# Layer 0 of a two-layer non-local kernel: y summed out of PSUM by VectorE, scaled by GpSimd, its colour part copied by ScalarE, and the keys' convolution cut into two 64-column strips

**Trace summary.** How to read it: one execution, slowest core, us unless ns; L and a number is a source line. 1 busy time by engine, 2 the same in 40 slices (tenths; PEclk the granted TensorE clock), 3 DMA queues, 4 the chain that set the end, 5 groups by cost and what they waited for, 6 DMA issues and landing times.

```text
span 5180.5 us, 193792 instructions
## 1 busy us (share of the span) xinstructions
PE 4948.6 (96%) x81760; PEld 3327.5 (64%) x81760; DVE 4029.3 (78%) x8157; ACT 3275.3 (63%) x6635; POOL 3518.1 (68%) x3850
## 2 busy tenths in 40 slices
PE   4999999999999978999999999999999999999999
PEld 3677777777777754666666666666666666666665
DVE  2888888888888877777777777778777778777775
ACT  0677676766677654666666666666666666666666
POOL 0444444444444445888888888888888888888888
PEclk9999999999999988999999999999999999999999
DMA  6666666666666631001001001001001000100000
GB/s 129 130 137 136 134 136 131 138 132 135 135 135 135 134 85 48 14 14 50 14 14 48 14 14 50 14 14 48 14 14 42 23 14 12 51 14 14 14 14 16
DMA packets 620413, 331.92 MB, mean 64 GB/s; under 512 B 583995, under 2 KB 585449, under 8 KB 615273
## 3 DMA queue, kind: packets, MB, share of 16 engines
q1 hardware_dynamic: 619561, 319.60, 26.0%
HBM read 211.25 MB, written 108.28 MB: 62 GB/s over the span
## 4 chain that ended last, share of the span: by engine, by line
PE 53%; DVE 5%; issue 4%; POOL 0%; ACT 0%; DMA 0%; SPq 0%; DVEq 0%; POOLq 0%; ACTq 0%
PE o_ps L1159 18%; PE st_ps L1146 10%; PE st_ps L1144 10%; PE mx_ps L1117 7%; DVE part_max L1401 4%; PE mx_ps L1125 2%; PE m_ps L1105 2%; PE m_ps L1140 1%; PE m_ps L1173 1%; PE m_ps L1167 1%; PE m_ps L1174 1%; POOL probs_low L1088 0%; DVE v_f L1442 0%; DMA x_sb<-layer_out 0%; PE mx_ps L1131 0%
## 5 line engine op out<-in xcount | busy, mean ns | idle before, releaser
L1088 POOL TENSOR_TENSOR probs_low<-probs 128x512 f16<-128x512 f32 x2592 | 2655.0, 1048 | 609.0 <-ACT probs L1304 595.3
L1304 ACT ACTIVATE probs<-st_ps 128x512 f32<-128x512 f32 x2592 | 1499.2, 596 | 990.8 <-PE st_ps L1146 979.4
L1401 DVE TENSOR_REDUCE part_max<-mx_ps 128x2 f32<-128x1024 f32 (+1 forms) x1440 | 1541.7, 1114 | 278.3 <-PE mx_ps L1117 266.4
L1159 PEld LDWEIGHTS o_ps<-v_t,probs 128*128 128x128 bf16 x20736 | 1103.5, 98 | 673.4 <-issue 440.0
L1146 PE MATMUL st_ps<-q_hl,k_hi 128*128 128x512 f32 x2592 | 1497.4, 584 | 0.0
L1159 PE MATMUL o_ps<-v_t,probs 128*128 128x65 f16 (+1 forms) x20736 | 1383.2, 195 | 1.9 <-POOL probs_low L1088 1.8
L1159 PE MATMUL o_ps<-v_t,probs_low 128*128 128x65 f16 x10368 | 1048.9, 192 | 0.0
L841 POOL TENSOR_TENSOR probs_low<-probs 128x336 f16<-128x336 f32 x576 | 430.5, 747 | 906.8 <-ACT probs L673 906.8
L1144 PE MATMUL st_ps<-q_mx,k_lo 128*128 128x512 bf16 x2592 | 988.6, 381 | 4.9 <-DVE q_mx L1412 4.7
L1159 PEld LDWEIGHTS o_ps<-v_t,probs_low 128*128 128x128 f16 x10368 | 816.9, 99 | 0.0
L673 ACT ACTIVATE probs<-neg_s,lifted 128x336 f32<-128x336 f32 x576 | 331.4, 575 | 507.6 <-DVE lifted L762 496.7
(11 more groups left out here) (160 smaller groups left out, 7764.1 us busy)
## 6 DMA issues: line engine op xcount, KB each, us to landing
g_far<-layer_g SPq DMA_DIRECT2D x96, 720.0 KB, 5.5
g_near<-layer_g SPq DMA_DIRECT2D x96, 432.0 KB, 4.8
x_rows<-in_x_dram SPq DMA_DIRECT2D x96, 384.0 KB, 3.6
layer_out<-z_row SPq DMA_DIRECT2D x96, 384.0 KB, 4.5
x_sb<-layer_out SPq DMA_DIRECT2D x32, 1152.0 KB, 9.4
out_dram<-res SPq DMA_DIRECT2D x144, 256.0 KB, 2.0
layer_g<-g_parts SPq DMA_DIRECT2D x96, 288.0 KB, 3.3
gr_win<-rgb_fields_padded SPq DMA_DIRECT2D x480, 33.5 KB
```

The costliest lines, as they stand in the source:

```text
L1088: pool.tensor_tensor(probs_low[:, kt % RING_P, :], probs[:, kt % RING_P, :], prob_high(kt), ALU.subtract).then_inc(low_done, 1)
L1159: mm = pe.matmul(out, part[:, q * P:(q + 1) * P], some, start=(kt == 0 and q == 0 and n == 0), stop=(kt == KT - 1 and n == 2), skip_group_ ...
L1304: act.activation(probs[:, kt % RING_P, :], st_ps[:, kt % 2, :], ACT.Exp).then_inc(exp_done, 1)
L1401: dve.tensor_reduce(part_max[:, :].rearrange("p (half q s) -> p half q s", half=2, s=SUBS)[:, :, tile, sub], mx_ps[:, use % MX:use % MX + ...
```

**Starting point.**

- time, median of 3 runs: 5189.43 us
- the profiled execution: time, span: 5182.23 us, 5180.5 us
- granted TensorE clock: 0.988
- busy over the span: PE, PEld: 96%, 64%
- busy over the span: DVE, ACT, POOL: 78%, 63%, 68%

**Reference program.**

```python
g  = neighborhoods(conv1x1(x, g_w, g_b))            # values, 8 frames x 17 taps
th = neighborhoods(conv1x1(x, theta_w, theta_b))    # keys
ph = conv1x1(x, phi_w, phi_b)                       # queries
attn = softmax(einsum('pfc,pck->pfk', ph, th))
y    = einsum('pfk,pkc->pfc', attn, g)
f_r  = relu(a + b) / 17                             # rgb attention, no softmax
y_r  = einsum('pft,pti->pfi', f_r, g_r)
out  = conv1x1(y, W_w, W_b) + conv1x1(y_r, rgb_W_w, rgb_W_b) + x
```

**Change tried.** The three partial sums are added by one reduction straight out of PSUM; GpSimd then multiplies the sum by the reciprocal of the softmax sum, and ScalarE copies the colour part out of PSUM. Value matmuls wait for both readers of the bank. The keys' convolution writes its two halves of frames to partitions 0 to 63 and 64 to 127 of one bank, as one job in the second tile; the queries' convolution takes its two banks in the other order.

```diff
-            def conv_th(h, t, bank):
-                pe.matmul(bank[:, 0:HALF], w_th[:, :], x_rows[:, t % XR, h * HF:(h + 1) * HF, :],
-                          start=True, stop=True).then_inc(th_done, 1)
+            def conv_th(t):
+                for h in range(2):
+                    mm = pe.matmul(mc_ps[h * CI:(h + 1) * CI, 0:HALF], w_th[:, h * CI:(h + 1) * CI],
+                                   x_rows[:, t % XR, h * HF:(h + 1) * HF, :], start=True, stop=True,
+                                   skip_group_check=True)
+                mm.then_inc(th_done, 1)
...
                 if more and ct == 1:
-                    conv_th(0, r + LEAD, mc_ps)
-                if more and ct == 2:
-                    pe.wait_ge(g_summed, r + (LEAD + 1))
-                    conv_th(1, r + LEAD, mb_ps)
+                    pe.wait_ge(b_ready, r * 2 + 2)
+                    pe.wait_ge(q_ready, r * 2 + 2)
+                    conv_th(r + LEAD)
                 if ahead and ct == 3:
                     if more:
-                        pe.wait_ge(th_ready, r * 2 + (2 * LEAD + 1))
+                        pe.wait_ge(g_summed, r + (LEAD + 1))
+                    else:
+                        pe.wait_ge(b_ready, r * 2 + 1)
+                        pe.wait_ge(q_ready, r * 2 + 1)
+                    conv_ph(0, r + 1, mb_ps)
+                if ahead and ct == 4:
+                    if more:
+                        pe.wait_ge(th_ready, r * 2 + (2 * LEAD + 2))
                     else:
                         pe.wait_ge(b_ready, r * 2 + 2)
                         pe.wait_ge(q_ready, r * 2 + 2)
-                    conv_ph(0, r + 1, mc_ps)
-                if ahead and ct == 4:
-                    if more:
-                        pe.wait_ge(th_ready, r * 2 + (2 * LEAD + 2))
-                    conv_ph(1, r + 1, mb_ps)
+                    conv_ph(1, r + 1, mc_ps)
...
                 if n > 0:
-                    pe.wait_ge(y_divided, n)
+                    pe.wait_ge(y_summed, n)
+                    pe.wait_ge(rgb_taken, n)
...
+            def take_rgb(n):
+                act.wait_ge(y_summed, n + 1)
+                act.copy(y_sb[:, n % TILES, 0, :], y_ps[:, GP * CI:(GP + 1) * CI]).then_inc(rgb_taken, 1)
...
                     if n >= 2:
                         take_t(n - 2)
+                    if n >= 3:
+                        take_rgb(n - 3)
...
-            def take_th(h, t, bank):
-                dve.wait_ge(th_done, t * 2 + h + 1)
+            def take_th(h, t):
+                half = slice(h * CI, (h + 1) * CI)
+                dve.wait_ge(th_done, t + 1)
                 dve.tensor_scalar(th[0:CI, t % TH, 3:3 + WIDTH, h * HF:(h + 1) * HF],
-                                  bank[0:CI, 0:HALF].rearrange("p (f c) -> p c f", f=HF), B_TH[0:CI], None,
+                                  mc_ps[half, 0:HALF].rearrange("p (f c) -> p c f", f=HF), B_TH[half], None,
...
-            def divide(n):
-
-                ct = n % TILES
+            def sum_y(n):
+
                 dve.wait_ge(exp_done, n + 1)
-                dve.reciprocal(factor[:, ct, 0:GP], sums[:, ct:ct + 1].broadcast_to([P, GP])).then_inc(inverted, 1)
-                dve.wait_ge(inverted, n + 1)
+                if n >= 2:
+                    dve.wait_ge(y_ready, n - 1)
+                dve.reciprocal(inverse[:, n % 2:n % 2 + 1], sums[:, n % TILES:n % TILES + 1]).then_inc(inverted, 1)
                 dve.wait_ge(pv_done, n + 1)
-                dve.tensor_tensor(y_sb[:, ct, 0:GP + 1, :], y_ps[:, 0:(GP + 1) * CI].rearrange("p (a k) -> p a k", k=CI),
-                                  factor[:, ct, :].rearrange("p (a o) -> p a o", o=1).broadcast_to([P, GP + 1, CI]),
-                                  ALU.mult).then_inc(y_divided, 1)
-                dve.wait_ge(y_divided, n + 1)
-                dve.tensor_reduce(y_sb[:, ct, GP + 1, :], y_sb[:, ct, 0:GP, :].rearrange("p a k -> p k a"),
-                                  AX.X, ALU.add).then_inc(y_ready, 1)
+                dve.tensor_reduce(y_sum[:, n % 2, :], y_ps[:, 0:GP * CI].rearrange("p (a k) -> p k a", k=CI),
+                                  AX.X, ALU.add).then_inc(y_summed, 1)
...
+            def scale_y(n):
+
+                r, ct = divmod(n, TILES)
+                pool.wait_ge(inverted, n + 1)
+                pool.wait_ge(y_summed, n + 1)
+                if r > 0:
+                    pool.wait_ge(yt_done, r * 2 - 1 + ct // 3)
+                pool.tensor_tensor(y_sb[:, ct, 1, :], y_sum[:, n % 2, :],
+                                   inverse[:, n % 2:n % 2 + 1].broadcast_to([P, CI]), ALU.mult).then_inc(y_ready, 1)
...
                     rgb_weights(ct, n)
+                    if n >= 3:
+                        scale_y(n - 3)
```

More of the change, by code:

```diff
@@ L224, in layer0 @@
         sums = sb("sums", [P, TILES])
-        factor = sb("factor", [P, TILES, GP + 1])
+        inverse = sb("inverse", [P, 2])
+        y_sum = sb("y_sum", [P, 2, CI])
         f_relu = sb("f_relu", [RK, 2, P])
@@ L231, in layer0 @@
         ident16f = sb("ident16f", [P, P], F16)
-        y_sb = sb("y_sb0", [P, TILES, GP + 2, CI])
+        y_sb = sb("y_sb0", [P, TILES, 2, CI])
         y_t = sb("y_t0", [P, 3 * P])
@@ L280, in layer0 @@
         inverted = sem("inverted0")
-        y_divided = sem("y_divided")
+        y_summed = sem("y_summed")
+        rgb_taken = sem("rgb_taken")
         y_ready = sem("y_ready0")
@@ L422, in start_g @@
             def start_g(r):
-                pe.wait_ge(b_ready, r * 2 + 2)
-                pe.wait_ge(q_ready, r * 2 + 2)
+                pe.wait_ge(b_ready, r * 2 + 1)
+                pe.wait_ge(q_ready, r * 2 + 1)
                 pe.wait_ge(x_loaded[(r + LEAD) % XR], times(r + LEAD, XR))
@@ L439, in _ @@
                 if t > 0:
-                    pe.wait_ge(th_ready, 2 * t - 1)
-                conv_th(0, t, mc_ps)
-                if t > 0:
                     pe.wait_ge(th_ready, 2 * t)
-                conv_th(1, t, ma_ps)
-            pe.wait_ge(th_ready, 2 * LEAD - 1)
-            conv_ph(0, 0, mc_ps)
+                conv_th(t)
             pe.wait_ge(g_summed, LEAD)
-            conv_ph(1, 0, mb_ps)
+            conv_ph(0, 0, mb_ps)
+            pe.wait_ge(th_ready, 2 * LEAD)
+            conv_ph(1, 0, mc_ps)
             start_g(0)
@@ L495, in turn_y @@
                     mm = pe.transpose(ma_ps[:, n * P:(n + 1) * P],
-                                      y_sb[:, 3 * h + n, GP:GP + 2, :].rearrange("p a k -> p (a k)"), ident[:, :])
+                                      y_sb[:, 3 * h + n, :, :].rearrange("p a k -> p (a k)"), ident[:, :])
                 mm.then_inc(yt_done, 1)
@@ L511, in job_y @@
                     pe.wait_ge(y_ready, r * TILES - 3)
+                    pe.wait_ge(rgb_taken, r * TILES - 3)
                     turn_y(0)
@@ L518, in job_y @@
                     pe.wait_ge(y_ready, r * TILES)
+                    pe.wait_ge(rgb_taken, r * TILES)
                     turn_y(1)
@@ L657, in _ @@
                 cut_rest(t)
-            for h, bank in enumerate((mc_ps, mb_ps)):
+            for h, bank in enumerate((mb_ps, mc_ps)):
                 take_b(h, 0, bank)
@@ L699, in _ @@
                     if ct in (3, 4) and r + 1 < HEIGHT:
-                        take_b(ct - 3, r + 1, (mc_ps, mb_ps)[ct - 3])
-            for n in (HEIGHT * TILES - 2, HEIGHT * TILES - 1):
-                take_t(n)
+                        take_b(ct - 3, r + 1, (mb_ps, mc_ps)[ct - 3])
+            n = HEIGHT * TILES
+            take_rgb(n - 3)
+            for m in (n - 2, n - 1):
+                take_t(m)
+                take_rgb(m)
             for h in range(2):
@@ L709, in _ @@
             dve.memset(g_near[:, :, :, :], 0.0).then_inc(zeroed, 1)
-            dve.memset(factor[:, :, :], 1.0).then_inc(zeroed, 1)
             dve.wait_ge(consts, 16 * NCONST)
             dve.tensor_tensor(B_OUT, B_OUT, B_OUT_R, ALU.add).then_inc(w_ready, 1)
-            dve.wait_ge(zeroed, 3)
+            dve.wait_ge(zeroed, 2)
             dve.wait_ge(th_zeroed, 2)
             dve.wait_ge(w_ready, 8)
-            def take_th(h, t, bank):
-                dve.wait_ge(th_done, t * 2 + h + 1)
+            def take_th(h, t):
+                half = slice(h * CI, (h + 1) * CI)
+                dve.wait_ge(th_done, t + 1)
                 dve.tensor_scalar(th[0:CI, t % TH, 3:3 + WIDTH, h * HF:(h + 1) * HF],
-                                  bank[0:CI, 0:HALF].rearrange("p (f c) -> p c f", f=HF), B_TH[0:CI], None,
+                                  mc_ps[half, 0:HALF].rearrange("p (f c) -> p c f", f=HF), B_TH[half], None,
                                   ALU.add).then_inc(th_ready, 1)
@@ L746, in _ @@
                 take_g(t)
-                take_th(0, t, mc_ps)
-                take_th(1, t, ma_ps)
+                for h in range(2):
+                    take_th(h, t)
                 take_g_low(t)
-            for h, bank in enumerate((mc_ps, mb_ps)):
```

(12 more changed lines are left out.)

**Effect.** Run time went up by 1.1%.

| | before | after |
|---|---|---|
| time, median of 4 runs each | 5190.81 us (5188.64 to 5194.94) | 5249.30 us (5239.24 to 5253.93) |
| ratio, 95% interval | 1 | 1.0107 (1.0093 to 1.0121) |
| the profiled execution: time, span | 5182.23 us, 5180.5 us | 5247.66 us, 5245.9 us |
| granted TensorE clock | 0.988 | 0.991 |
| busy from 200 to 1700 us: PE | 1466.3 us | 1384.2 us |

What follows compares the result with a forecast made beforehand. Layer 0 was taken as bound by TensorE's in-order stream and a nearly equal ScalarE chain; about 0.22 us (second tile) and 0.13 us (fourth), summed as 0.33 us times 92 rows, gave 30 us slower, 5218 us, range 5160 to 5245.

Steps and rivals of the forecast that it cites:

- the stream ties with ScalarE's chain in the third tile: Third tile: value weights load 0.06 us behind ACT's copy, so the half convolution (0.86 us) leaving there becomes a wait.
- the colour copy costs about 0.22 us in the second tile: Second tile: value matmuls also wait for ACT's 64-column copy, estimated 0.2 to 0.25 us behind the copy before it.
- 0.13 us net in the fourth tile's value matmuls: Fourth tile: the colour copy delays the value matmuls by 0.22 us, less some 0.08 us of slack.
- nothing elsewhere: Other tiles of a row: no added time, since they carry more TensorE work than the chain.
- two strips side by side take 0.84 us off the row: Keys' convolution: two strips of 64 columns packed into one tile run side by side, taking 0.84 us per row off TensorE's stream.
- VectorE's relief is off the path: Every tile: DVE loses a multiply of 424 ns, which is off the path.
- The prediction's other way out: Freed DVE masks earlier, chain 0.4 us shorter in one tile per row, about 5150 us; faster by over 0.2%: chance 0.2.

**Why the prediction had the direction and missed the size.**

The prediction was a slowdown of 30 us, 5218 us with a range of 5160 to 5245. Measured were 58 us, 5249.3 us, outside the range. The direction held, and so did the step that the freed time turns into a wait; what the colour copy costs was priced at less than a third in the fourth tile, and came right by luck in the second. The sum itself is slightly off: 0.22 and 0.13 us make 0.35 and not 0.33 us a row, and 30 us on 5189 make 5219, which moves the forecast by less than 4 us.

The main cause: in the fourth tile of a row the value matmuls come 3.70 us behind the third tile's scores, where they came 3.25 us behind before. The 0.70 us that the keys' convolution gave up in the third tile lie in just that stretch, so they turned into waiting, with 0.45 us on top. What the value matmuls wait for is ScalarE's copy of the colour part, which ends 0.11 us behind the copy of the probabilities. The wait for it was put ahead of three others in TensorE's stream, and these run only after it; written so that they run before it, the matmuls came at 3.28 us, 0.41 us earlier. With y changed and the convolution left alone the kernel was 0.81% slower, with the convolution changed and y left alone 0.21%, with both 1.07%.

- The step that the stream ties with ScalarE's chain in the third tile, so that what leaves it there turns into a wait: right. With the pair of strips alone, 0.70 us left the third tile and 0.62 us came back in the fourth. With the pair issued in the third tile and not in the second, the second lost 0.79 us, the third and fourth together nothing, and the kernel was 0.15% faster than the kernel before and not 1.07% slower.
- The step that the colour copy costs about 0.22 us in the second tile: the number is right by luck. The value matmuls came 0.20 us later there, and with the copy on VectorE these 0.20 us were gone. But with the waits in another order and the copy left where it was, 0.09 of them went too, so the copy itself cost 0.11 us and a wait instruction behind it 0.09. The copy is recorded with 0.205 us, but its record starts before that of the copy ahead of it ends, and it ends only 0.108 us behind it in the median of 80 rows. Nor do the two durations that the estimate was taken from, 473 ns for 384 columns and 386 for 128, give 0.2 to 0.25 us: a line through them gives 0.36 us for 64 columns.
- The step of 0.13 us net in the fourth tile's value matmuls: this term failed. It measured 0.45 us. The prediction added only the copy's own duration to the chain. But the fourth tile is the one where the value matmuls of a new row also wait for transfers, and there the wait for the copy stood first of four wait instructions. In one row's trace the three behind it took 0.32 us after it, which the stream had hidden as long as the last open wait was on the weight load itself. With the waits written in another order the matmuls came 0.41 us earlier in the median of 80 rows, and the term would have been 0.03 us, as the copy adds 0.11 us and the slack was 0.07.
- The step of nothing elsewhere: right for the first, fifth and sixth tile, which kept their lengths within 0.01 us, but it left out the second tile's convolution (next point). It also missed a second wait beside the first. GpSimd scales y behind its two older jobs in each tile; in the third tile it ended 4.9 us behind the scores, and the turning of y in the fourth came right behind it. In the changed kernel this added nothing that can be told from the late value matmuls, but with the waits put in another order alone the fourth tile stayed at 4.12 us, and the row fell by only 0.10 us; with the scaling moved ahead as well the tile fell to 3.67 us and the row by 0.54 us, and with both edits the kernel was 0.21% above the kernel before.
- The step that two strips side by side take 0.84 us off the row: too large. They ran side by side, but 0.70 us left the third tile, and the second grew by 0.15 us: the matmul block ahead of the pair grew from 0.70 to 0.79 us, as the pair's weights loaded late, and the pair took 0.80 us where one full-width convolution took 0.74. The prediction put these 0.15 us at nothing. The Trainium skill ("TensorEngine Tiling (Array Packing)", Key Properties) says that a change of tiling mode drains TensorE; the trace agrees in its direction, with these 0.15 us, though no run took the change of mode away by itself.
- The step that VectorE's relief is off the path: right. It was busy for 0.35 us less per tile and no value matmul came earlier for it. The prediction's other way out, a chain that is 0.4 us shorter as VectorE masks earlier, came in part and bought nothing: in the second tile the copy of the probabilities ended 3.12 us behind the scores and not 3.31, but the third tile's value matmuls, which need it, had not waited for it before; in the third tile, where it counts, it ended 3.12 us behind them in both kernels.

Summed up for a row: 0.20 us by the copy and the wait behind it and 0.15 by the pair in the second tile, 0.45 in the third and fourth by the late value matmuls, and some 0.04 behind them, together the 0.83 us from 18.11 to 18.94. By kind, the wait instructions make 0.50 us of it, the copy itself 0.15 and the pair 0.15; but in the fourth tile GpSimd's scaling alone keeps nearly the whole of the same time, so the two have to go together. In 92 rows the 0.83 us are 77 us; the profiled layer 0 lost 66.9 us, as the deviations of single tiles from their medians, longer and shorter ones taken together, came to 11 us less than before. What makes them was not tried; the waits name only "issue" for most.

**What to carry to other kernels.**

Work taken off the busiest engine is worth something only in a stage where no chain of another engine ends at the same moment; here taking half of a convolution out of the third tile, where TensorE then waited for ScalarE, bought nothing, and moving the pair of strips out of the second tile, where TensorE waits for nothing behind it, into the third took the time from 1.07% above the kernel before to 0.15% below it. When a single buffer gets a second reader, ask where that reader stands in its own engine's order, and put the wait that opens last on the instruction that needs it, with the older ones ahead of it (in this kernel by writing it first in the program). And when one wait is taken away and the stage keeps its length, look for a second one beside it before the theory is dropped.

**What the runs showed of the hardware.**

- A wait instruction in TensorE's stream that is already fulfilled is not free once the stream stands: with one open wait ahead of three others these followed one another 0.106 us apart in one row's trace, and putting the open one last brought the matmuls forward by 0.41 us in the median of 80 rows. While matmuls are running these waits are hidden: in the kernel before, three of them ran within the 0.52 us of the scores' weight loads, and the value weights followed with no idle time.
- The releaser that the view names for a weight load was the copy of the probabilities, although the wait that opened last was the colour copy's; the matmuls' own row named the right one (L691). With several wait instructions ahead, both rows have to be read.
- Two ScalarE copies out of PSUM, one behind the other, overlap in their records: the colour copy of 128x64 is recorded with 205 ns and ended 108 ns behind the copy of 96x512 ahead of it, in the median of 80 rows. What a short copy adds to a chain is the second number.
- GpSimd's subtraction of 128x336 took 1.77 us for 0.75 when VectorE's subtraction of two SBUF operands (0.68 us) ran beside it, in each of the 72 tiles between 300 and 1700 us where the two met and in no other; in the kernel before, the same VectorE instruction stretched GpSimd's next operation instead, 1.23 us for 0.46 (the two lines below). Estimated from these numbers, GpSimd's scaling would end at 3.9 and not 4.9 us behind the third tile's scores without this meeting, and the turning of y would not wait for it. The Trainium skill ("SBUF — State Buffer", SBUF: two separate sides) says that a VectorE operation with two SBUF inputs and a GpSimd operation contend for one pair of ports, that whichever starts first holds it, and that the other is blocked. The contention is what the trace shows, but here GpSimd's had started first, 0.49 us ahead, and it was GpSimd's that grew, by 1.03 us, more than VectorE's whole 0.68 us, while VectorE's kept its length. Why it grew by more is not shown.

```profile
1010.26 1.23 POOL L836 TENSOR_TENSOR f_rgb<-f_relu,rgb_mask 110x128 f32<-110x128 f32 x1
1010.50 0.67 DVE L743 TENSOR_TENSOR g_parts<-g_rest 96x512 bf16<-96x512 f32 x1
```

- VectorE's sum of three parts read straight from PSUM was no slower than from SBUF: 345 ns for 373 in the mean.
